# The first softmax round of a token-mixing tower in another order, and one pair's exact parts on another engine

### What does this kernel compute?

```python
q = q * cos + _rotate_half(q) * sin
k = k * cos + _rotate_half(k) * sin
...
scores = jnp.einsum('bhtd,bhsd->bhts', q, k) / jnp.sqrt(jnp.float32(HD))
scores = jnp.where(causal[None, None], scores, jnp.float32(-1e+30))
att = jax.nn.softmax(scores, axis=-1)
y = jnp.einsum('bhts,bhsd->bhtd', att, v).transpose(0, 2, 1, 3).reshape(Bx, Tx, Cx)
x = x + y @ wo.T
```

### What was edited?

The first rounds are written out. On PE all three score products of batch 0 come before the last projection; those of batch 1 are spread out, the stacks of tiles 4 and 5 go between and ahead of the last products, and the maxima of batch 1 are turned last. On DVE the second half of pair 1's exact parts comes right after the maxima of batch 0 are copied out, ahead of batch 1's reductions. ACT takes the copies of tiles 4 and 5 before batch 0's last exponentials. Pair 3's exact parts leave DVE, and POOL makes them before its head sums of batch 2.

```diff
-        STACK_B = {(0, 1): 4, (0, 2): 5, (1, 0): 6, ...
+        STACK_B = {(1, 0): 6, ...
...
             def pair_parts(p):
-                pool.wait_ge(S["v_ready"], 3)
+                pool.wait_ge(S["v_ready"], p + 1)
...
-                    pool.wait_ge(S["parts2_ready"], i + 1)
+                    pool.wait_ge(S["parts2_ready"], 6 * (p - 2) + i + 1)
...
+                if b == 3:
+                    pair_parts(3)
                 if b in RMS_ROWS:
                     third_split(RMS_ROWS[b])
...
                 for u in range(3):
+                    if u == 2 and b == 0:
+                        stacked(4)
+                        stacked(5)
...
             row_max(0)
             exact_parts(1)
             max_out(0)
+            exact_parts_end(1)
             for b in range(B + 1):
                 if b + 1 < B:
                     row_max(b + 1)
                 if b == 0:
-                    exact_parts_end(1)
                     rotary(2)
                     ln2_a(3)
                 if b == 3:
                     rotary(3)
-                if b == 4:
-                    exact_parts_end(3)
...
-                if b == 3:
-                    exact_parts(3)
...
             def stack(g):
                 p = g // 4
-                if p == 2:
-                    pe.wait_ge(S["parts2_ready"], 6)
+                if p >= 2:
+                    pe.wait_ge(S["parts2_ready"], 6 * (p - 1))
                 else:
-                    pe.wait_ge(S["split_ready"], min(p, 2) + 1)
+                    pe.wait_ge(S["split_ready"], p + 1)
...
             scores_for_max(0, 0)
             scores_for_max(0, 1)
+            scores_for_max(0, 2)
             project(TILES - 1)
-            scores_for_max(0, 2)
             rows(2)
-            qkv(2)
...
-            for b in range(B + 1):
+            scores_for_max(1, 0)
+            qkv(2)
+            max_rows(0)
+            scores_for_max(1, 1)
+            scores_shifted(0, 0)
+            scores_shifted(0, 1)
+            stack(4)
+            scores_for_max(1, 2)
+            stack(5)
+            scores_shifted(0, 2)
+            max_rows(1)
+            for b in range(1, B + 1):
                 if b + 1 < B:
                     scores_for_max(b + 1, 0)
-                    if b == 0:
-                        max_rows(0)
                     scores_for_max(b + 1, 1)
```

More of the change, by code:

```diff
@@ L186, in tower @@
         QKV_BANK = (5, 5, 2, 0)
-        STACK_B = {(0, 1): 4, (0, 2): 5, (1, 0): 6, (1, 1): 7, (2, 1): 8, (2, 2): 9, (3, 0): 10, (3, 1): 11, (4, 1): 12, (4, 2): 13,
+        STACK_B = {(1, 0): 6, (1, 1): 7, (2, 1): 8, (2, 2): 9, (3, 0): 10, (3, 1): 11, (4, 1): 12, (4, 2): 13,
                    (5, 0): 14, (5, 1): 15}
```

### What does the profiler show before the change?

How to read it: one execution, slowest core, us unless ns; L and a number is a source line. 1 busy time by engine, 2 the same in 40 slices (tenths; PEclk the granted TensorE clock), 3 DMA queues, 4 the chain that set the end, 5 groups by cost and what they waited for, 6 DMA issues and landing times.

```text
span 264.4 us, 6593 instructions
## 1 busy us (share of the span) xinstructions
PE 230.4 (87%) x2456; PEld 159.7 (60%) x2465; DVE 183.4 (69%) x440; ACT 163.6 (62%) x293; POOL 142.8 (54%) x177
## 2 busy tenths in 40 slices
PE   8978779879998999997799877997689899999986
PEld 3645445367676786885576655773256465566665
DVE  4137458732378578677879898866887669986572
ACT  2478754849877597753255534565667966666660
POOL 6997001113366574373081723667977576678771
PEclk9999999979999999998589999999999999999999
DMA  2575100000000000000000000000000000000000
GB/s 45 147 179 136 33 4 1 2 0 0 2 1 2 0 0 4 2 1 0 2 0 2 0 2 1 2 2 0 0 4 2 2 2 20 2 12 11 4 24 20
DMA packets 7467, 4.48 MB, mean 17 GB/s; under 512 B 6500, under 2 KB 6796, under 8 KB 7436
## 3 DMA queue, kind: packets, MB, share of 16 engines
q1 hardware_dynamic: 7436, 4.06, 6.5%
HBM read 3.53 MB, written 0.52 MB: 15 GB/s over the span
## 4 chain that ended last, share of the span: by engine, by line
PE 22%; DVE 21%; issue 5%; ACT 3%; POOL 2%; POOLq 0%; DVEq 0%; ACTq 0%
PE bank L1241 20%; DVE nmx L1027 3%; DVE shared L1204 3%; ACT shared L714 1%; DVE oT L1054 1%; POOL shared L406 1%; PE bank L1459 1%; ACT qT L727 1%; DVE ex L1035 1%; DVE rec L1053 1%; DVE nmT L1044 1%; DVE bank L1178 1%; DVE nmr L1036 1%; DVE bank L1098 1%; DVE bank L1097 1%
## 5 line engine op out<-in xcount | busy, mean ns | idle before, releaser
L1241 PE MATMUL bank<-early 64*64 64x256 f32 (+4 forms) x561 | 60.4, 356 | 10.7 <-DVE early L774 2.7
L406 POOL TENSOR_TENSOR shared<-shared 128x512 f16<-128x512 f32 x44 | 51.0, 1160 | 18.3 <-ACT shared L714 17.0
L1241 PEld LDWEIGHTS bank<-early 64*64 64x64 f32 (+3 forms) x561 | 32.3, 128 | 30.2 <-issue 7.1
L1204 DVE SCALAR_TENSOR_TENSOR shared<-bank,qT 128x512 f32<-128x512 f32 x44 | 30.1, 688 | 13.7 <-ACT qT L727 12.3
L344 POOL TENSOR_TENSOR stat<-stat,neghalf 128x4 f32<-128x4 f32 x16 | 16.2, 1013 | 42.6 <-DVE stat L859 29.3
L1241 PE MATMUL bank<-qT,shared 128*128 128x256 f32 x112 | 31.8, 396 | 3.8 <-DVE shared L885 3.0
L727 ACT ACTIVATE qT<-bank 128x512 f32<-128x512 f32 x44 | 26.3, 597 | 13.6 <-PE bank L1241 13.6
L714 ACT CAST shared<-shared 128x512 f16<-128x512 f32 x44 | 27.0, 615 | 7.8 <-DVE shared L1204 7.3
L439 POOL TENSOR_TENSOR oTx<-oT,oTx 128x512 f16<-128x512 f32 x16 | 19.1, 1191 | 19.5 <-ACT oTx L617 19.5
L1241 PE MATMUL bank<-onehot,w3h 128*128 128x512 f16 x88 | 26.3, 380 | 3.7 <-DVE shared L1204 3.4
L1241 PE MATMUL bank<-onehot,w1h 128*128 128x512 f16 x88 | 26.2, 379 | 0.0
(11 more groups left out here) (225 smaller groups left out, 483.2 us busy)
## 6 DMA issues: line engine op xcount, KB each, us to landing
early<-in_tcn_w_dram SPq DMA_DIRECT2D x2, 320.0 KB, 4.3
w1s<-in_w1m_dram SPq DMA_DIRECT2D x2, 256.0 KB, 3.6
qT<-in_w3m_dram SPq DMA_DIRECT2D x2, 256.0 KB, 3.5
out_dram<-L SPq DMA_DIRECT2D x8, 64.0 KB, 1.7
qw<-in_attn_q_dram SPq DMA_DIRECT2D x2, 128.0 KB, 2.9
hTs<-in_w2m_dram SPq DMA_DIRECT2D x1, 256.0 KB
cos<-in_cos_t_dram SPq DMA_DIRECT2D x2, 96.0 KB, 2.3
sin<-in_sin_t_dram SPq DMA_DIRECT2D x2, 96.0 KB, 2.1
```

Of the source, the lines that this page charges most:

```text
L406: nc.gpsimd.tensor_tensor(hhx[:, i, 1, :], hh[:, u % RING, :], hhx[:, i, 0, :], ALU.subtract).then_inc(S["lo_ready"], 1)
L1204: V_.scalar_tensor_tensor(hh[:, u % RING, :], bank[2 + u % 2][:, :], HH_SCALE / FFN_SCALE, sil[:, u % 2, :], ALU.mult, ALU.mult).then_inc( ...
L1241: return nc.tensor.matmul(out_, l_, r_, start=a, stop=z, skip_group_check=skip)
```

### What were the times without the change?

| what | before |
|---|---|
| median of 3 runs | 265.33 us (265.09 to 265.80) |
| the profiled execution, its own time | 266.08 us |
| its span in the trace | 264.4 us |
| PE busy | 230.4 us (87%) |
| DVE busy | 183.4 us (69%) |
| ACT busy | 163.6 us (62%) |
| POOL busy | 142.8 us (54%) |

### What did the forecast say?

The prediction took batches 0 to 4 as bound by a chain alternating between DVE and PE, with PE at half clock just after the first round. First round 1.4 us plus pair 3 1.0 us gave 2.4 us: 262.9 us, range 261.3 to 264.8.

### What happened to the run time?

The kernel now needs 1.1% less time.

| | before | changed |
|---|---|---|
| median of 4 runs each | 265.55 us (265.09 to 265.80) | 262.19 us (261.80 to 262.79) |
| ratio | | 0.9889, 95% interval 0.9851 to 0.9927 |
| the profiled execution, its own time | 266.08 us | 261.80 us |
| its span in the trace | 264.4 us | 260.1 us |
| granted clock, mean of the span | 0.974 | 1.000 |

A forecast was written before the change was run, and what follows sets the result against it.

The forecast's parts named there:

- the first round's own sum: Batches 0 to 4 of the softmax: late start and wait removed, new DVE wait against, stacks' gain for; 1.4 us.
- The late third product: Batch 0's last reduction started 0.87 us late, its score product queued behind the last projection; going ahead removes this.
- The 0.79 us that DVE stood for PE ahead of batch 2: After its rotary work DVE waited 0.79 us for PE before batch 2's maxima; the new order removes this.
- The new wait of 1.1 us at half clock: Batch 1's last score tile stands behind two shifted tiles and a stack; perhaps 1.1 us of new DVE wait.
- The stacks out of PE's way: First round: both stacks are out of PE's way later, worth some 0.8 us.
- The second half of pair 1's exact parts ahead of batch 1's reductions: Pair 1's stack waited until 130.52 for this half, about 1.39 us; it now runs before batch 1's maxima.
- Pair 3, 1.0 us: POOL makes the exact parts by about 159.5; PE reaches the stack near 159.9 instead of 160.90, so 1.0 us goes.
- The way to the other side: Longer half clock eats the first round's gain, POOL finishes pair 3 1.2 us after 160.90; about 266.5 us; slower 0.09.

The follow-up runs named there:

- the first round alone: The changed kernel with pair 3's exact parts put back on DVE; 263.39 us, ratio 0.9953 to the kernel before.
- pair 3 alone: The kernel before with only pair 3's exact parts moved from DVE to POOL; 264.11 us, ratio 0.9971.

### Why the prediction held, and which of its terms were off

The forecast was 262.9 us, and the time fell from 265.55 to 262.19 us. The direction and the two places were right. The forecast gain was 2.4 us, and it was 3.36 us that went; a whole term, the clock, was missing, and two others hung on a half clock that did not stay. That the first round's own sum came out near is partly luck: 1.4 us were forecast (0.87 and 0.79 and 0.8, less 1.1), and the traces at full clock give 1.24 us (0.78 and 0.46). The 0.79 us and the 1.1 us, neither of which the order moved at full clock, nearly cancelled.

**The main cause of the result is two things of like size.** Executions of either kernel differ in the clock that PE was granted (1.2 or 2.4 GHz). Of 81 executions of the kernel before 20 had full clock throughout, and they took 263.94 us in the median, where all 81 took 265.35 us. Of 10 executions of the changed kernel 7 had full clock, at 262.08 us, and all 10 took 262.24 us. So the new order, with pair 3's parts on POOL, is worth 1.86 us at equal, full clock, and the medians lie some 1.3 us further apart because the clock falls less often. The traces give 2.14 us for the same three places (0.78, 0.46 and 0.90 us below). That PE's idle time brings the fall was shown by a kernel in the old order with ten useless matmuls put into PE's idle places: 9 of 12 executions at full clock, against 11 of 35 executions of the kernel before beside them, and 0.6 us faster (0.0 to 1.2) for doing more. The Trainium skill, in "TensorE: Matmul & The Clock Gate", section "What's actually happening", has the clock set by how busy PE has been recently; the runs agree. Not all of the 1.3 us need be the new order's doing: some traces have a fall near 57 us, ahead of all that was changed. Both traces with a mean clock of 0.974 had one, 22 of the 81 executions of the kernel before had a mean of 0.981 or less, and none of the ten of the changed kernel. Without these 22 the median is 264.95 us, so up to 0.4 us may be chance.

**The late third product, 0.87 us: right, and the largest part of the first round at full clock.** Batch 0's last reduction waited 0.87 us, because its score product stood behind a projection that waited for POOL. With the old order held at full clock it took 12.37 us from batch 0's first reduction to batch 2's, and in the changed kernel 11.59 us: 0.78 us. With this product put back alone into its old place the changed kernel took 264.19 us, 0.48% less than the kernel before instead of 1.03%: 1.5 us of the gain were lost, more than the 0.8, and the clock stayed full in only one of 12 executions. With it moved alone in the old kernel the time was 264.14 us, 1.4 us faster. The prediction saw the wait and not that PE's idle place ahead of that projection (1.03 us) goes with the fall of the clock.

**The 0.79 us that DVE stood for PE ahead of batch 2: not the order's to give.** The prediction added it to what the new order removes. It was made by the half clock: in the old order DVE does not stand there at all, neither with the clock held at full by extra matmuls nor in a second trace of the kernel before, where the clock was back at full by 130 us.

**The new wait of 1.1 us at half clock: it did not come.** The prediction took it off for batch 1's last score product, which in PE's new list stands behind two shifted score tiles and a stack, on the assumption that the stretch from 126 to 132 us runs at 0.50 whatever stands in it. In the changed kernel's trace the clock there is 1.00 and DVE's reductions of batch 1 run without a gap. This is the step that failed: the granted clock was taken as a property of the stretch, when it largely followed from the waits ahead of it. The wait itself is real at half clock: with the third product put back the clock was at half there, and DVE stood 0.65 us for batch 1's last product, where the kernel before at half clock had 0.39 us. So the term was also too large.

**The stacks out of PE's way, 0.8 us: 0.46 us.** The transposes of tiles 4 and 5 leave their place beside batch 2's score products. Batch 2's to batch 4's first reduction took 14.75 us in the old order at full clock and 14.29 us in the new. In the old order batch 2's third reduction waited 0.56 us for PE, and in the new it does not.

**The second half of pair 1's exact parts ahead of batch 1's reductions: no gain of its own.** With this move alone the kernel took 266.22 us, 0.9 us slower than before. In the new order the stack of tile 4 starts 5.97 us after batch 0's first reduction instead of 9.86 us; that PE's new list needs this move was argued and not tested, as no kernel had the new list without it.

**Pair 3, 1.0 us: 0.9 us.** The stack of tile 12 starts 11.44 us after batch 4's first reduction, not 12.34, and just the same in a kernel with this part alone (264.11 us). POOL took 6.02 us, where 5.3 were worked out from its busy time, which leaves out the gaps between its 12 instructions. POOL's end and PE's own list now meet at that stack: three copies made twice delayed it by 1.36 us. DVE did this work in some 2.9 us, so POOL takes twice as long and it still pays: on DVE the two halves had other work between them and lay from 154.59 to 160.85 us (6.26 us) in the trace of before, beginning 0.8 us after the rotary, where POOL begins within 0.2 us of it and goes through. The Trainium skill's "GPSIMD Engine Reference", section "Engine selection", puts GpSimd at roughly half of VectorE's speed for operations with two inputs. The factor is smaller in this case: the subtraction of 128x384 took 0.91 us on POOL and 0.56 us on DVE, 1.6 times as long.

**The way to the other side** was a longer half clock, with POOL finishing pair 3 some 1.2 us too late. Neither came. PE's waits ahead of the last projection and the next qkv product were 1.03 and 0.68 us, and in the new order 0.61 us (for DVE, ahead of batch 0's third product) and 0.24 us; the clock stayed full in 7 of 10 executions. POOL ended in time for a stack 0.90 us earlier than before.

What stays open: at full clock, the third product moved alone showed no gain (263.90 to 264.76 us), though its trace at a lower clock shows the stack 0.87 us earlier; and the first round alone gained 0.70 us there, where the traces give 1.24 us. So times at full clock are not explained to better than about half a microsecond. And parts of the change do not add up in the medians (1.25 us for the first round alone and 0.8 us for pair 3 alone, 3.4 us together), as each kernel has its own share of executions at full clock.

### What carries over to other kernels?

Read the granted clock of a stretch before counting its durations: where PE stands at half clock behind a few short waits, the first question is what removing those waits gives back in clock, and a handful of useless matmuls in the idle places can show it. Compare two orders at equal clock, execution by execution, else a term of the clock is booked as one of the order. When work moves to a slower engine, look along every in-order queue for what will now stand behind it: with one step of the normalisation moved to POOL, DVE waited 1.18 us for a product queued behind its transposes and the times hardly moved (261.99 us); with that product put ahead the wait was 0.56 us and the time 261.46 us.

### What did the runs show of the hardware that was not expected?

- The clock fell to half in executions of one and the same kernel at different places: near 57 us, after 124 us, and at 153 to 157 us. In the first trace of the kernel before, PE had stood 1.03 us for POOL and 0.68 us for ACT's copy ahead of the fall after 124 us. In 14 traces none of the five with PE's old list, or with the third product alone moved in it, kept full clock from 120 to 135 us without extra matmuls; of the six with PE's whole new list and no extra matmuls, one fell there.
- One wait does not decide it: in the changed kernel PE stood 1.52 us for DVE ahead of 130.67 us and the clock stayed at 1.00, while with the first round alone the same wait of 1.52 us, ahead of 130.54 us, was followed by a fall at 131 us.
- What a fall costs depends on the engine that sets the stretch. A fall of 3 to 4 us near 57 us, where PE was busy for 4.62 of 5.00 us, cost about 1.5 us: from the first residual sum on DVE to batch 0's first reduction it was 107.2 us in the three traces with that fall and 105.6 to 106.1 us in the eleven without. Some 10 us at half clock from 124 to 134 us, where DVE's work takes most of the round, put batch 2's reductions only 1.2 us later than at full clock.
- Before anything that differs, the first residual sum on DVE started anywhere from 13.15 to 14.72 us in the 14 traces, so 1.6 us of a single execution's time may be its start; landmarks were therefore measured from batch 0's first reduction.
